# First attention with all scores in one batch, the output bias on GpSimd, and a new order of steps

## The diff under test

The scores of both halves are issued in one TensorE step, behind both waits for the buffers of the probabilities. `bias_out` becomes a full fp32 tile: it is loaded to all partitions, the values' share is added to it once by six products with the bias column widened to 128 columns, and GpSimd adds the tile to `h_all` of a sequence once its normalised copy exists; `add_output` waits for that. The product with ones goes. All four lists of steps have a new order.

```diff
-    bias_out = sb("bias_out", [P, D], F16)
...
+    bias_out = sb("bias_out", [P, D], F32)
+    bv_wide = sb("bv_wide", [P, CH, P], F32)
...
-            for r in (0, 32):
-                sp.dma_start(stage_bout[r:r + 1, :], A["L0_attn_proj_b"]).then_inc(wide_loaded, 16)
+            sp.dma_start(bias_out[:], A["L0_attn_proj_b"].partition_broadcast(P)).then_inc(wide_loaded, 16)
...
+            def add_bias(s, u):
+                pool.wait_ge(y_ready, s + 1)
+                nc.gpsimd.tensor_tensor(h_all[:, seq(s)], h_all[:, seq(s)], bias_out[:], ALU.add).then_inc(bias_added, 1)
+
             def turn(run):
-                run(copy_y, 2)
                 run(gather, 0)
-                run(add_base, 1)
                 run(rsqrt, 1)
+                run(add_bias, 5)
+                run(copy_y, 1)
+                run(add_base, 0)
...
             def turn(run):
-                run(pt_high, 2, 1)
-                run(take_qk, 1, 3)
-                run(v_high, 1, 0)
-                run(exps, 1, 0, 0)
                 run(v_high, 1, 1)
                 run(xt_high, 0)
                 run(exps, 1, 1, 0)
+                run(exps, 1, 0, 0)
+                run(exps, 1, 0, 1)
+                run(take_qk, 0, 0)
+                run(exps, 1, 1, 1)
+                run(take_qk, 0, 1)
+                run(pt_high, 1, 0)
+                run(take_qk, 0, 2)
+                run(pt_high, 1, 1)
+                run(take_qk, 0, 3)
+                run(v_high, 0, 0)
                 run(ot_high, 2, 0)
                 run(ot_high, 2, 1)
-                run(take_qk, 0, 0)
-                run(pt_high, 1, 0)
-                run(take_qk, 0, 1)
-                run(exps, 1, 0, 1)
-                run(exps, 1, 1, 1)
-                run(take_qk, 0, 2)
...
             def add_output(t, u):
                 dve.wait_ge(out_filled, t + 1)
+                dve.wait_ge(bias_added, t + 1)
                 nc.vector.scalar_tensor_tensor(h_all[:, seq(t)], bank_o[0][:, 0:D], 1.0 / W2, h_all[:, seq(t)],
                                                ALU.mult, ALU.add).then_inc(h_ready, 1)
...
             def turn(run):
-                run(row_sums, 3, 1)
-                run(normalise, 3, 1)
-                run(xt_low, 1)
-                run(v_low, 2, 1)
-                run(minima, 2, 1)
-                run(ot_low, 3, 0)
-                run(ot_low, 3, 1)
-                run(pt_low, 2, 0)
+                run(ln_stats, 1)
+                run(row_sums, 5, 1)
+                run(normalise, 5, 1)
+                run(row_sums, 5, 0)
+                run(normalise, 5, 0)
+                run(pt_low, 4, 0)
+                run(pt_low, 4, 1)
+                run(ot_low, 5, 0)
+                run(v_low, 3, 0)
+                run(ot_low, 5, 1)
+                run(minima, 3, 0)
+                run(xt_low, 2)
+                run(ln_aggr, 1)
+                run(v_low, 3, 1)
+                run(minima, 3, 1)
+                run(ln_apply, 1)
+                run(add_output, 5)
                 run(embed, 0, 0)
                 run(embed, 0, 1)
-                run(add_output, 3)
-                run(ln_stats, 0)
-                run(ln_aggr, 0)
-                run(minima, 1, 0)
-                run(pt_low, 2, 1)
-                run(ln_apply, 0)
-                run(row_sums, 2, 0)
-                run(v_low, 1, 0)
-                run(normalise, 2, 0)
...
-            def scores(t, u, j):
-                pe.wait_ge(qk_ready[2 * j], t + 1)
-                pe.wait_ge(qk_ready[2 * j + 1], t + 1)
-                wait(pe, pt_lo_ready[j], t)
-                for c in range(3):
-                    col = slice((3 * j + c) * P, (3 * j + c + 1) * P)
-                    for x in range(2):
-                        r = slice(64 * x, 64 * x + 64)
-                        last = mm(bank_st[j][:, x, c * P:(c + 1) * P], q[u][r, col], k[u][r, col], True, True)
-                last.then_inc(scores_filled[j], 1)
+            def scores(t, u):
+                for j in range(4):
+                    pe.wait_ge(qk_ready[j], t + 1)
+                for j in range(2):
+                    wait(pe, pt_lo_ready[j], t)
+                for j in range(2):
+                    for c in range(3):
+                        col = slice((3 * j + c) * P, (3 * j + c + 1) * P)
+                        for x in range(2):
+                            r = slice(64 * x, 64 * x + 64)
+                            last = mm(bank_st[j][:, x, c * P:(c + 1) * P], q[u][r, col], k[u][r, col], True, True)
+                    last.then_inc(scores_filled[j], 1)
...
-                if j == 0:
-                    last.then_inc(out_half, 1)
-                else:
-                    mm(dst, ones_rows[:], bias_out[:], False, True).then_inc(out_filled, 1)
+                last.then_inc((out_half, out_filled)[j], 1)
 
             def turn(run):
-                run(scores, 2, 1)
-                run(transpose_o, 3, 0)
-                run(transpose_prob, 2, 0, 0)
-                run(transpose_o, 3, 1)
-                run(project, 1, 0)
                 run(transpose_prob, 2, 1, 0)
-                run(project, 1, 1)
-                run(project_out, 3, 0)
+                run(transpose_prob, 2, 0, 1)
                 run(project, 1, 2)
-                run(project_out, 3, 1)
-                run(transpose_prob, 2, 0, 1)
-                run(scores, 1, 0)
                 run(transpose_prob, 2, 1, 1)
                 run(project, 1, 3)
+                run(transpose_o, 3, 1)
                 run(project, 1, 4)
+                run(transpose_o, 3, 0)
+                run(project, 1, 5)
+                run(scores, 1)
+                run(transpose_y, 0)
+                run(project_out, 3, 0)
+                run(project_out, 3, 1)
+                run(project, 0, 0)
+                run(weigh_values, 2, 1)
+                run(project, 0, 1)
                 run(weigh_values, 2, 0)
-                run(project, 1, 5)
-                run(weigh_values, 2, 1)
-                run(transpose_y, 0)
+                run(transpose_prob, 1, 0, 0)
```

More of the change, by code:

```diff
@@ L213, in first_attention @@
     stage_bias = sb("stage_bias", [97, QK], F32)
-    stage_bout = sb("stage_bout", [33, D], F32)
-    bout_hi = sb("bout_hi", [33, D], F16)
+    bias_out = sb("bias_out", [P, D], F32)
+    bv_wide = sb("bv_wide", [P, CH, P], F32)
     bqk_hi = sb("bqk_hi", [97, QK], F16)
@@ L273, in first_attention @@
     h_ready = sem("a_h_ready")
+    bv_widened = sem("a_bv_widened")
+    bias_added = sem("a_bias_added")
     def seq(s):
@@ L283, in first_attention @@
     SMALL = 16 * (7 + 2 * sizes[3] - 1)
-    WIDE = 16 * 9
+    WIDE = 16 * 8
     block = nc.Block()
@@ L439, in _ @@
             nc.vector.memset(ones_rows[:], 0.0).then_inc(id_step, 1)
-            nc.vector.memset(bias_out[:], 0.0).then_inc(id_step, 1)
             nc.vector.memset(neg_low[0:64, :], 0.0).then_inc(id_step, 1)
@@ L447, in _ @@
                 nc.vector.memset(v_hi[u][:, :, HD:VW], 1.0).then_inc(id_step, 1)
-            dve.wait_ge(id_step, 10)
+            dve.wait_ge(id_step, 9)
             nc.vector.memset(ones_rows[0:1, :], 1.0).then_inc(id_step, 1)
@@ L461, in _ @@
                                            ).then_inc(cs_ready, 1)
-            done = 17
+            done = 16
             def number(n):
@@ L569, in to_lo @@
                 return nc.vector.scalar_tensor_tensor(dst, src, W_SCALE, hi, ALU.mult, ALU.subtract)
+            dve.wait_ge(wide_loaded, WIDE)
+            nc.vector.tensor_copy(bv_wide[:], bv_col[:].unsqueeze(2).to_broadcast([P, CH, P])).then_inc(bv_widened, 1)
             dve.wait_ge(weights_ready, 1)
@@ L581, in _ @@
             dve.wait_ge(bias_sum, 1)
[L582 to L591, removed]
+            nc.vector.tensor_tensor(bias_out[:], bank_o[0][:, 0:D], bias_out[:], ALU.add).then_inc(split_step, 1)
             dve.wait_ge(weights_ready, 7)
@@ L594, in _ @@
             to_lo(w_v.b_lo[0:DB, :], stage_v[0:DB, 1, :], w_v.b_hi[0:DB, :]).then_inc(split_step, 1)
-            dve.wait_ge(split_step, 13)
+            dve.wait_ge(split_step, 8)
             nc.vector.memset(stats[0][:], 0.0).then_inc(const_done, 1)
@@ L629, in _ @@
             pe.wait_ge(wide_loaded, WIDE)
-            for r in (0, 32):
-                for c in range(CH):
-                    last = mm(bank_o[0][r:r + 1, 0:D], bv_col[:, c:c + 1], stage_p[:, c, :], c == 0, c == CH - 1)
+            pe.wait_ge(bv_widened, 1)
+            for c in range(CH):
+                last = mm(bank_o[0][:, 0:D], bv_wide[:, c, :], stage_p[:, c, :], c == 0, c == CH - 1)
             last.then_inc(bias_sum, 1)
@@ L713, in project_out @@
                     mm(dst, ot_hi[:, c, :], wp_lo[:, c, :], False, False)
-                    last = mm(dst, ot_lo[:, c, :], wp_hi[:, c, :], False, False)
-                if j == 0:
-                    last.then_inc(out_half, 1)
-                else:
```

(23 more changed lines are left out.)

## The program it belongs to

```python
h = tok(x, ...)                     # four table rows and a position, weighted and summed
y = layernorm(h)
q, k, v = heads(y @ qkv_w.T + qkv_b)            # 12 heads of 64
attn = softmax(q @ k.T / 8)
h = h + concat(attn @ v) @ proj_w.T + proj_b    # the part that is changed
h = h + ffn(layernorm(h))           # second attention and mixture of experts
```

## The kernel as it stood

| | before |
|---|---|
| median of 3 runs (lowest to highest) | 2135.82 us (2135.02 to 2137.61) |
| profiled execution, its span | 2135.47 us, 2133.2 us |
| busy over the span | PE 1850.7 us (87%), DVE 1589.2 (75%), ACT 1368.3 (64%), POOL 1070.6 (50%) |

### Its profile

The page is one execution under the profiler, slowest core; times in us unless marked ns, Lnnn a source line. Parts: engine busy times, 40 slices in busy tenths (PEclk is TensorE's granted clock), DMA queues, the critical chain, the costliest instruction groups (busy, mean ns, idle before and its releaser), DMA issues. The chain is left out here.

```text
span 2133.2 us, 76301 instructions
## 1 busy us (share of the span) xinstructions
PE 1850.7 (87%) x24252; PEld 1620.9 (76%) x24253; DVE 1589.2 (75%) x4373; ACT 1368.3 (64%) x3632; POOL 1070.6 (50%) x2445
## 2 busy tenths in 40 slices
PE   3999999999999996999999989970699999999920
PEld 2888888888888883787777777760589988988920
DVE  5777778787777774788888888863677767777756
ACT  3777777777777772887877777761666655665610
POOL 3343434343444321477777777772355555555520
PEclk8999999999999996999999999985899999999965
DMA  4110100101010101000000000002621222221247
GB/s 104 27 27 23 26 24 25 25 25 25 24 26 24 26 12 52 13 33 28 27 30 30 30 26 28 30 31 67 171 79 61 66 62 62 67 63 61 67 149 223
DMA packets 71240, 106.38 MB, mean 50 GB/s; under 512 B 22925, under 2 KB 54269, under 8 KB 71171
## 3 DMA queue, kind: packets, MB, share of 16 engines
q0 software_dynamic: 28032, 68.99, 10.9%
q1 hardware_dynamic: 33923, 30.23, 5.4%
q10 hardware_dynamic: 9216, 6.30, 0.9%
HBM read 65.98 MB, written 39.48 MB: 49 GB/s over the span
## 5 line engine op out<-in xcount | busy, mean ns | idle before, releaser
L1728 ACT ACTIVATE hf<-banks,b 128x256 f32<-128x256 f32 x432 | 204.0, 474 | 175.5 <-PE banks L1864 136.9
L1864 PE MATMUL banks<-w_hi,h_hi 128*128 x864 | 213.1, 247 | 10.8 <-issue 5.8
L398 ACT ACTIVATE prob<-banks,low 128x128 f32<-128x128 f32 x768 | 219.9, 379 | 0.0
L1864 PE MATMUL banks<-w_hi,h_lo 128*128 x864 | 212.6, 246 | 0.0
L1864 PE MATMUL banks<-w_lo,h_hi 128*128 x864 | 212.5, 246 | 0.0
L1836 DVE CAST h_hi<-hf 128x256 f16<-128x256 f32 x432 | 133.2, 308 | 102.7 <-PE banks L1864 90.4
L1101 ACT ACTIVATE u_prob<-banks,u_low 128x128 f32<-128x128 f32 x768 | 205.6, 404 | 5.3 <-DVE u_low L1242 5.0
L1671 POOL DMA_INDIRECT y_tokens<-y_out,dest_now x144 | 152.6, 1060 | 86.0 <-issue 74.5
L1840 DVE TENSOR_TENSOR h_lo<-hf,h_hi 128x256 f16<-128x256 f32 x432 | 183.0, 424 | 10.4
L539 DVE TENSOR_TENSOR pt_lo<-banks,pt_hi 128x768 f16<-128x768 f32 x128 | 122.6, 958 | 71.7 <-ACT pt_hi L406 71.5
L406 ACT CAST pt_hi<-banks 128x768 f16<-128x768 f32 x128 | 101.9, 796 | 109.4 <-PE banks L681 55.0
(11 more groups left out here) (330 smaller groups left out, 7500.5 us busy)
## 6 DMA issues: line engine op xcount, KB each, us to landing
x_rows<-x_queue POOLq DMA_DIRECT2D x72, 258.0 KB, 3.2
y_rows<-y_tokens SPq DMA_DIRECT2D x64, 192.0 KB, 3.1
out<-h_all ACTq DMA_DIRECT2D x64, 96.0 KB, 3.3
staged_w<-in_L_ffn_w SPq DMA_DIRECT2D x8, 576.0 KB, 6.6
staged_w<-in_L_ffn_w SPq DMA_DIRECT2D x8, 384.0 KB, 3.1
staged_w<-in_L_ffn_w SPq DMA_DIRECT2D x16, 192.0 KB, 4.7
y_tokens<-y_out,dest_now POOLq DMA_INDIRECT x144, 2.4
x_queue<-zeros SPq DMA_DIRECT2D x8, 258.0 KB, 2.7
```

The source lines that it names most:

```text
L398: last = nc.scalar.activation(prob[j][:, x, c, :], bank_st[j][:, x, c * P:(c + 1) * P], ACT.Exp, bias=low[j][:, x, c:c + 1], scale=-1.0)
L1728: nc.scalar.activation(hf[c % DEPTH][:], bank_h[c % DEPTH][:, 0:TILE], ACT.Gelu, bias=b1[:, bass.ds(expert[u] * HC + c, 1)], scale=1.0 / W ...
L1864: return nc.tensor.matmul(dst, lhsT, rhs, start=start, stop=stop, **k)
```

## A guess before measuring

The prediction took TensorE to bound the first attention; 5 us for the pass with ones and 9 us for one entry into the half-height scores made 14 us saved, giving 2122 us, range 2115 to 2134.

## Timing with the edit

Change in run time: -1.5%.

| | before | after |
|---|---|---|
| median (lowest to highest) | 2135.42 us (2134.48 to 2137.61), 4 runs | 2104.77 us (2100.45 to 2105.02), 4 runs |
| profiled execution, its span | 2135.47 us, 2133.2 us | 2105.02 us, 2103.4 us |

The ratio is 0.985, 95% interval 0.9833 to 0.9867: 31 us less. The forecast was 2122 us, 14 us less, with a range from 2115 to 2134. The direction was right and the gain was more than twice as large.

The account below looks back on a forecast made before the run.

Parts of the forecast that it names:

- TensorE's stream sets the time of the stage: First attention: TensorE, busy all 200 us between 400 and 600 us, is the bound; what leaves its stream shortens the stage.
- the product with ones costs 0.08 us a turn, 5 us: TensorE in the first attention: dropping the pass with ones saves 0.08 us in each of 64 sequences, 5 us in all.
- one batch saves 0.14 us a turn, 9 us: Half-height score products: one entry fewer saves 0.09 plus 0.05 us, times 64, 9 us; the products, 0.87 a half, stay.
- the new order brings no waits: Steps of a turn: every TensorE step finds its operands, most tightly the values product of the first half.
- The strongest way to a slower kernel: VectorE's late output-bank read or minima hold TensorE 0.35 us a turn: 22 us lost, about 2144 us; slower 0.14.
- the bias on GpSimd is free: The bias moves to GpSimd, idle over half the time, far from the path: its embedding is added to several turns later.
- The set-up: Setting up the bias: changes by about a microsecond either way.

## Review

### Why the direction was right and the gain more than twice the forecast

**The main cause.** TensorE bounds the first attention, and twice in every turn it changed from products over 128 rows to the score products over 64 rows and back. Each such excursion cost about 0.3 us beside its products. The change makes one excursion of the two. With nothing else undone, the kernel with two batches that wait for nothing took 2123.1 us, 0.9954 of the kernel before against 0.985 with one batch. Its turn (the work on one sequence, 64 in all) took 11.79 us instead of 11.48, so the second excursion is worth 0.31 us in each turn, 20 us, of a measured gain of 31. With both the two batches and the product of ones put back, and with a wait of 0.1 us a turn that the first place of the second batch brought, the kernel took 2131.7 us against 2131.8 for the kernel before.

**That TensorE's stream sets the time of the stage: right.** It is busy all 200 us between 400 and 600 us before and after, at a granted clock of 1.00, which is the full 2.4 GHz. The turn became shorter by what left the stream.

**That the product with ones costs 0.08 us a turn, 5 us: right.** Putting one back cost 4.4 us in one pair of kernels, where the turn grew by 0.08 us, and 2.7 in the other, where it grew by 0.06; the second difference in time is within the scatter of these runs.

**That one batch saves 0.14 us a turn, 9 us: the step that failed.** The forecast looked for the price of the change only at the distances outside the batch, 0.09 ahead of it and 0.05 behind it, and took the 0.87 us from the first score product to the next other start as pure work that stays. Of that 0.87 only 0.67 was work. The first pair of passes held the stream for 0.21 us and the last for 0.21, where pairs in the middle follow each other at 0.11. So an excursion costs 0.09 + 0.20 and 0.01 to 0.05 behind it, 0.30 to 0.34, and not 0.14. The 0.20 could have been read from the trace before: 12 passes in six pairs at the spacing of the middle don't add up to 0.87. With 0.34 for the excursion that goes and 0.08 for the product, the same sum gives 0.42 us a turn, 27 us, which is what the turn lost.

**What the price is of: going into the half-height products and out of them.** When the score products ran over all 128 rows (which leaves out keeping the two heads of a product apart), the kernel took 2166.9 us with one batch and 2166.6 with two: the second batch had no price. In the kernel with two such batches the weight load of the next product started 0.10 to 0.11 us ahead of it, across the edges between the batches; with 64 rows the load at each edge started together with its own product. The page TensorEngine Tiling (Array Packing) of the Trainium skill says under Key Properties that changing the tiling mode drains TensorE. The trace agrees, and puts 0.30 to 0.34 us on going there and back. The half-height products also run two side by side; no run parts the height from that.

**That the new order brings no waits: right, and it is worth little by itself.** With all of TensorE's former work in the new order, in two batches without a wait, a turn took 11.85 us against 11.90 before: 3 to 4 us in 64 turns. That one batch needs the new order, or would gain as much in the old one, is not shown: no run has it. The strongest way to a slower kernel, VectorE's late read of the output bank holding TensorE, did not come about. How near such waits are was seen when the batch was split around the transposes of the next sequence, which then started only 0.14 us after VectorE ended its read of the values' low part from the bank that they overwrite: the turn took 11.90 us instead of 11.79.

**That the bias on GpSimd is free: right.** Its 64 additions take 0.58 us each, and nobody waited for them. These are the rows for the tile with the bias in the trace after; nothing stands under the last of them:

```profile
L353 POOL TENSOR_TENSOR h_all<-h_all,bias_out x64: 581/582/602, 72.5 to 752.7; 128x192 f32 x56, 128x192 f32<-128x192 f32 x8
...
who waited for it (us, times):
```

**The sum.** The second excursion 0.31 us a turn, the product with ones 0.06, the order 0.05: 0.42 us, 27 us in 64 turns. These are the steps from each kernel to the next, so they must add up to the whole; the check from elsewhere is the 0.34 and 0.08 read from the trace before alone. The set-up, forecast as about a microsecond either way, gave at most 1 us: the first transpose of the first sequence starts at 37.6 us instead of 38.6. In the two profiles, the second attention begins its first exponentials 27.4 us earlier (818.4 instead of 845.8 us) and the spans differ by 29.8, so 2.4 of them came in stages that the change does not touch. From that point to the end the profiles of the six kernels that compute the same took 1280.7 to 1287.4 us, though none of the edits is in these stages, so a gain of 2 or 3 us there can't be told from their scatter. The same holds for the kernel with all of TensorE's former work and no wait, which took 2125.9 us against 2132.5 where its turns explain 3 to 4. What makes these stages scatter is open; no run was made for it.

### What to carry to other kernels

On an engine that is always busy, price a group of instructions by the spacing of its middle members times their count, and compare that with the distance from its first start to the next start of something else: the difference is what its edges cost, and it can hide inside the group. On TensorE, put all products that use part of the rows into as few groups as the buffers allow; here one group fewer was worth 0.3 us a turn. When a part of such a kernel is put back to price it, look for a wait that its new place brings.

### What had not been expected of the hardware

Going from products over 128 rows to products over 64 and back costs 0.30 to 0.34 us: 0.09 ahead, 0.10 in the first pair, 0.10 in the last pair, and 0.01 behind when an fp16 product follows or 0.05 when fp32 transposes follow. The part ahead is the same whether fp32 transposes or fp16 products stand there (0.09 and 0.10), and with full height the fp32 scores had no price behind fp16 products (0.17 us, of which 0.16 is the product), so the price is not one of the data type. Two half-height fp32 passes side by side take 0.11 us, as one full-height pass does, so the pairing itself works: the 24 full-height passes took 2.67 us (1.33 and 1.34) against 1.34 for the 24 of half height without their edges.
